# A state-space loop with a seventh slot, gate projections in other steps, and the two Silu functions in two places

**Profile.** The page is one execution under the profiler, slowest core; times in us unless marked ns, Lnnn a source line. Parts: engine busy times, 40 slices in busy tenths (PEclk is TensorE's granted clock), DMA queues, the critical chain, the costliest instruction groups (busy, mean ns, idle before and its releaser), DMA issues. The chain is left out here.

```text
span 4173.3 us, 44204 instructions
## 1 busy us (share of the span) xinstructions
PE 3555.9 (85%) x14682; PEld 2303.9 (55%) x14682; DVE 2709.0 (65%) x4020; ACT 1902.0 (46%) x2906; POOL 2356.4 (56%) x1270
## 2 busy tenths in 40 slices
PE   6999999881999977888988888888888867279998
PEld 3555555570666653555555555555555557256665
DVE  5555555377621116889999998999988896764111
ACT  3333333220211215777777777777777752022121
POOL 1111111000765514999999999999999990057553
PEclk8999999955999988889899999999998975579999
DMA  1010110160254441000000000000000005125443
GB/s 64 31 31 30 42 34 20 36 194 10 65 124 111 126 114 37 6 16 16 9 8 16 16 16 16 16 16 16 16 16 11 11 11 157 53 50 128 104 123 69
DMA packets 199866, 206.65 MB, mean 50 GB/s; under 512 B 40064, under 2 KB 186368, under 8 KB 199696
## 3 DMA queue, kind: packets, MB, share of 16 engines
q1 hardware_dynamic: 171024, 169.87, 13.0%
q0 software_dynamic: 28672, 34.63, 4.9%
HBM read 153.01 MB, written 51.45 MB: 49 GB/s over the span
## 5 line engine op out<-in xcount | busy, mean ns | idle before, releaser
L1439 POOL TENSOR_TENSOR b_hc<-b_du,b_b_all 128x1024 f32<-128x1024 f32 x512 | 1199.7, 2373 | 117.3 <-PE b_ps_y L1752 103.1
L1584 ACT ACTIVATE b_ps_a<-b_delta,b_a_log 128x512 f32<-128x512 f32 x1024 | 687.6, 690 | 255.2 <-DVE b_hc L1858 251.0
L1752 PEld LDWEIGHTS b_ps_y<-b_ident,b_hc 128*128 128x128 f32 x4096 | 546.9, 157 | 198.4 <-issue 88.5
L1858 DVE TENSOR_TENSOR_SCAN b_hc<-b_ps_a,b_carry,b_hc 128x512 f32<-128x512 f32 x512 | 624.4, 1265 | 45.5 <-ACT b_ps_a L1584 26.4
L1752 PE MATMUL b_ps_y<-b_ident,b_hc 128*128 128x128 f32 x4096 | 616.8, 300 | 32.8 <-POOL b_hc L1449 32.8
L1858 DVE TENSOR_TENSOR_SCAN b_hc<-b_ps_a,b_hc 128x512 f32<-128x512 f32 x512 | 607.6, 1214 | 49.8 <-ACT b_ps_a L1584 28.5
L1873 DVE TENSOR_TENSOR b_hc<-b_hc,b_ps_c 128x1024 f32<-128x1024 f32 x352 | 422.0, 1199 | 53.5 <-PE b_ps_c L1759 52.6
L231 POOL TENSOR_TENSOR a_sq<-a_hs 128x1024 f32<-128x1024 f32 x16 | 30.9, 1934 | 674.6 <-DVE a_hs L506 674.6
L1449 POOL TENSOR_TENSOR b_hc<-b_hc,b_c_some 128x1024 f32<-128x1024 f32 x160 | 379.6, 2372 | 7.2 <-DVE b_carry L1864 3.7
L370 PE MATMUL a_ring<-a_h,a_w_mlp 128*128 128x512 f32 x768 | 344.5, 597 | 5.7 <-DVE a_h L477 5.7
L837 ACT ACTIVATE f_hid<-f_ring,f_b 128x512 f32<-128x512 f32 x128 | 88.0, 687 | 361.5 <-PE f_ring L916 361.5
(11 more groups left out here) (381 smaller groups left out, 5855.4 us busy)
## 6 DMA issues: line engine op xcount, KB each, us to landing
f_w<-in_f_w SPq DMA_DIRECT2D x32, 1024.0 KB, 6.5
g_w<-in_f_w SPq DMA_DIRECT2D x32, 1024.0 KB, 6.6
b_xr<-x SPq DMA_DIRECT2D x17, 512.0 KB, 4.4
a_xt<-in_x SPq DMA_DIRECT2D x16, 512.0 KB, 3.8
a_xr<-in_x SPq DMA_DIRECT2D x16, 512.0 KB, 4.7
x<-a_yt SPq DMA_DIRECT2D x16, 512.0 KB, 3.2
f_xt<-x SPq DMA_DIRECT2D x16, 512.0 KB, 4.5
rows_tab<-f_xn SPq DMA_DIRECT2D x16, 512.0 KB, 3.2
```

The lines of the kernel that those rows point to most:

```text
L1439: eng.tensor_tensor(hc[:, u % RING], du[:, Hu % 2, 2 * i:2 * i + 2], b_all[:, n].unsqueeze(1).broadcast_to([P, 2, CH]), ALU.mult).then_inc ...
L1584: eng.activation(ps_a[:, q % BANKS], delta[:, H % 2, 2 * i + j], ACT.Exp, scale=a_log[:, 2 * i + j, n:n + 1]).then_inc(a_ready, 1)
L1752: mm = eng.matmul(ps_y[:, t, j * P:j * P + P], hc[:, m % RING, j, t * P:t * P + P], ident[:, :], start=False, stop=m % NS == NS - 1, is_tr ...
L1858: eng.tensor_tensor_scan(h, ps_a[:, (2 * m + j) % BANKS], h, first, ALU.mult, ALU.add).then_inc(scanned, 1)
```

**Timings so far.**

| | before |
|---|---|
| time, median of 3 (lowest to highest) | 4172.97 us (4169.9 to 4181.62) |
| profiled execution: its own time / its span | 4175.11 / 4173.3 us |
| mean granted TensorE clock | 0.889 |
| busy, share of the span: TensorE / VectorE / ScalarE / GpSimd | 85% / 65% / 46% / 56% |
| from 1687.4 to 3393.1 us (15 half batches), busy: TensorE / VectorE / ScalarE / GpSimd | 1476.56 / 1540.86 / 1258.91 / 1596.18 us of 1705.70 |
| one scan over 128x512, with and without a carry (L1858) | 1265 / 1214 ns |
| one product with the C row on VectorE (L1873) | 1199 ns |
| one decay on ScalarE (L1584) | 690 ns |
| one product on GpSimd (L1439) | 2373 ns |

**Computes.**

```python
x_in, res = jnp.split(x @ W_in, 2, axis=-1)
x_conv = silu(_causal_dw_conv(x_in, conv_w, conv_b))
dt, Bm, Cm = jnp.split(x_conv @ W_x, [DT_RANK, DT_RANK + N_STATE], axis=-1)
delta = jax.nn.softplus(dt @ W_dt + b_dt)
A = -jnp.exp(A_log)
# the selective scan over the tokens, for each feature d and state n:
h = exp(delta * A) * h + delta * Bm * x_conv
y = einsum('bdn,bn->bd', h, Cm) + x_conv * D
return (y * silu(res)) @ W_out
```

**Patch.** The ring gets a seventh slot. Two of the four gate projections move: number 2 from step 20 to 19, number 3 from step 21 to 24 (and to the other side bank). The function with both Silus becomes two functions, each with its own load of the table for Exp behind it: the gates' Silu at step 12, the Silu of the next half batch's x at step 17.

```diff
@@ -1192,7 +1192,7 @@
     NH = B * L // CH
     STEPS = 2 * NS
     LAST = NH * STEPS
-    RING = 6
+    RING = 7
     BANKS = 3
     BC = 2 * NS
     XD = 3 * BC + DTR
@@ -1211,8 +1211,8 @@
              6: (("b", 11, 0), ("project", 1, 1)), 7: (("b", 12, 1), ("convolve", 0, 0)), 8: (("c", 3, 1),),
              9: (("b", 13, 1), ("project", 2, 0)), 10: (("b", 14, 1), ("convolve", 1, 0)), 11: (("b", 15, 1),),
              12: (("c", 4, 1), ("project", 3, 0)), 13: (("convolve", 2, 1),), 15: (("convolve", 3, 0),),
-             17: (("gate", 0, 1),), 18: (("gate", 1, 0),), 20: (("xdbl", 0, 0), ("gate", 2, 1)), 21: (("gate", 3, 1),),
-             22: (("delta", 0, 1),), 23: (("delta", 1, 1),), 24: (("delta", 2, 1),), 25: (("b", 0, 1), ("delta", 3, 0)),
+             17: (("gate", 0, 1),), 18: (("gate", 1, 0),), 19: (("gate", 2, 1),), 20: (("xdbl", 0, 0),),
+             22: (("delta", 0, 1),), 23: (("delta", 1, 1),), 24: (("delta", 2, 1), ("gate", 3, 0)), 25: (("b", 0, 1), ("delta", 3, 0)),
              26: (("b", 1, 1), ("c", 0, 0)), 27: (("b", 2, 1), ("out", 0, 0)), 28: (("b", 3, 1), ("out", 1, 0)),
              29: (("b", 4, 1), ("out", 2, 0)), 30: (("b", 5, 1), ("out", 3, 0)), 31: (("c", 1, 1), ("c", 2, 0))}
     FIRST = (("turn", 0, 0), ("turn", 1, 1), ("project", 0, 0), ("convolve", 0, 1), ("project", 1, 0), ("convolve", 1, 1),
@@ -1507,15 +1507,15 @@
                         eng.wait_ge(times_c_pool, pool_before[STEPS * (G - 1) + NS + BY_POOL[k]] + 1)
                     eng.activation(c_some[:, k], src, ACT.Copy).then_inc(done, 1)
 
-            def silus(H):
-
-                if H + 1 < NH:
-                    wait_taken(eng, H + 1, "convolve", 3)
-                    eng.activation(tail[:, :, :], xin[:, :, CH:CH + PAD], ACT.Copy).then_inc(tail_saved, 1)
-                    eng.activation(xc[:, (H + 1) % 2], xc[:, (H + 1) % 2], ACT.Silu).then_inc(xc_ready, 1)
-                if H >= 0:
-                    wait_taken(eng, H, "gate", 3)
-                    eng.activation(sres[:, H % 2], sres[:, H % 2], ACT.Silu).then_inc(gates_ready, 1)
+            def silu_gates(H):
+                wait_taken(eng, H, "gate", 3)
+                eng.activation(sres[:, H % 2], sres[:, H % 2], ACT.Silu).then_inc(gates_ready, 1)
+                eng.preload_act_table_set("natural_log_exp_and_others")
+
+            def silu_xc(G):
+                wait_taken(eng, G, "convolve", 3)
+                eng.activation(tail[:, :, :], xin[:, :, CH:CH + PAD], ACT.Copy).then_inc(tail_saved, 1)
+                eng.activation(xc[:, G % 2], xc[:, G % 2], ACT.Silu).then_inc(xc_ready, 1)
                 eng.preload_act_table_set("natural_log_exp_and_others")
 
             def high(G):
@@ -1592,7 +1592,7 @@
             eng.wait_ge(setup, SETUP)
             for name, k, b in FIRST:
                 if name == "xdbl":
-                    silus(-1)
+                    silu_xc(0)
                     high(0)
                     middle(0)
                     continue
@@ -1627,8 +1627,10 @@
                         decay(q)
                 if H < NH and s == 9:
                     times_d(2 * H + 1)
-                if H < NH and s == 17:
-                    silus(H)
+                if H < NH and s == 12:
+                    silu_gates(H)
+                if H < NH - 1 and s == 17:
+                    silu_xc(H + 1)
                 if H < NH - 1:
                     if s == 22:
                         times_d(2 * H + 2)
```

**Estimate beforehand.** The prediction took VectorE's scans to set the pace in the state-space loop, with GpSimd close behind. Its terms summed to minus 2.7 us per half batch, times 16 minus 43 us: 4130 us, range 4085 to 4172.

**Effect.** About level: a run takes 0.48% more time than it did.

| | before | changed |
|---|---|---|
| time, median (lowest to highest), 8 runs each | 4171.66 us (4165.43 to 4181.62) | 4194.55 us (4182.46 to 4206.62) |
| ratio, 95% interval | | 1.0048 [1.0035, 1.0062] |
| profiled execution: its own time / its span | 4175.11 / 4173.3 us | 4193.44 / 4191.7 us |
| first decay to last gated product, profiled execution | 1614.1 to 3441.8 us | 1612.1 to 3460.6 us |

The changed kernel is 0.48% slower, 22.9 us. In the profiled executions the loop, from its first decay to its last gated product, grew from 1827.7 to 1848.5 us: 20.8 us, so the loss lies there.

The account below looks back on a forecast made before the run.

Parts of the forecast that it names:

- The stop at step 12 costs 2.3 us per half batch: State-space loop, step 12: ScalarE's added stop of some 7.0 us, 4.7 covered by three decay slots, adds 2.3 us per half batch.
- the gates found ready save 1.3: Gated product: with the gates' Silu at step 12 it finds them ready, minus 1.3 us per half batch.
- the shorter stop at step 17: ScalarE at step 17: the stop shrinks from 6.4 to about 4.5 us and should be hidden.
- the forecast had 7.0: ScalarE at step 12: two table loads and one Silu, 4.5 us, with a decay and two waiting copies some 7.0 us.
- the forecast had 4.7: VectorE at step 12: three decay slots cover four of its operations, about 4.7 us.
- the way to the other side: New stop also idles TensorE's next convolution: loss about 5 us per half batch, slot brings nothing, near 4195 us; slower 0.12.
- Moving the gate projections takes away 1.7 of VectorE's 7.0 us for decays and C rows: Steps 20 and 21: relieving TensorE, where ScalarE stood 4.0 us, removes 1.7 of VectorE's 7.0 us per half batch.
- The seventh slot removes 2.0 of 2.4 us: State-space loop: GpSimd runs one step further ahead, removing about 2.0 of VectorE's 2.4 us wait per half batch.

**Why the change is slower, and the prediction was wrong.**

The prediction was 4130 us, 43 us faster; the kernel took 4194.55 us, 23 us slower. **The main cause is the stop of ScalarE at step 12 that the second place for a Silu makes, and in it the two added table loads.** With both Silus back together at step 17 and the other two parts kept, the kernel took 4157.34 us, 37 us less and 0.3% faster than before. With the long function left at step 12 but replaced by a Copy that needs no table load, it took 4147.70 us, 47 us less. The Silus in two places alone, put into the kernel before, cost 33 us.

The profile of the changed kernel shows how the stop costs. TensorE stands 3.1 us behind it in each of 15 half batches, and in 11 of them its granted clock fell behind the gap, to 0.61 to 0.65 over the next 4.4 us; these took 115.7 to 116.9 us. Half batches 2, 4 and 6, where the clock stayed at 1.00 behind the same gap, took 112.4 to 112.9 us, hardly more than the 112.4 to 112.8 us (from half batch 2 on) of the kernel with both Silus back at step 17. So nearly all that the changed kernel loses against that one goes with the clock behind the gap. That is a comparison of half batches within traces; no run holds the clock up behind the gap, and why it fell in some half batches and not in others stays open.

Point by point, as the prediction put it:

- *The stop at step 12 costs 2.3 us per half batch, the gates found ready save 1.3.* The saving was right (1.26 us at step 19), and the shorter stop at step 17 was hidden, as forecast. The new stop was mis-sized: VectorE waits 3.3 us behind it, 2.5 us for the decay and the rest for C rows from TensorE. That the 2.5 us is close to the 2.3 forecast is luck: at the stop that begins at 2466.35 us the awaited decay ended 6.2 us after the start of the first load, where the forecast had 7.0 (its own parts, 4.5 us with a decay of 0.69 and two copies of 0.60, add up to 6.3), and VectorE had work for 3.7 us of it, where the forecast had 4.7. The step that failed is that only the decays were counted. TensorE also stood, 3.1 us at each stop, because the convolution of step 13 needs a side bank that ScalarE reads out behind its stop, and behind 11 of 15 such gaps its clock fell. The prediction named this as the way to the other side, near 4195 us, and gave it too little weight. That the number fits is partly luck: its terms, 5 us lost and nothing from the slot against 3.0 saved, add up to about 4205 us, and the waits behind the stop were 3.3 us and not 5. Net, this part cost 37 us instead of 16.
- *Moving the gate projections takes away 1.7 of VectorE's 7.0 us for decays and C rows.* This step failed most, by 28 us: forecast minus 27, measured plus 1 us with the Silus together (4156.08 with the seventh slot alone, 4157.34 with the moved projections too), and plus 20 us beside the split Silus (4174.15 against 4194.55). The relief at steps 21 to 25 came, 2.30 to 0.50 us per half batch. But projection 3 went to step 24, where the trace of the changed kernel shows TensorE at granted clock 0.50 (2507 to 2517 us; the trace before has 0.50 there too); it takes 3.78 us there instead of 1.88, ScalarE stands before its read-out with the decays behind, and VectorE got a new wait of 3.6 us at step 26. With projection 3 alone back that wait was 0.8 us, yet the kernel took 4189.14 us, only 5 us less, since the waits at the earlier steps came back; the other 15 us go with projection 2 at step 19, where TensorE waits for a bank behind ScalarE's stop of step 17. Why projection 2 costs this only beside the split Silus was not tried; the traces show that the clock fell behind TensorE's gap at step 13 in 6 half batches of 15 with both projections back, in 9 with projection 2 moved and in 11 with both moved (in three of the 6 it fell within the gap).
- *The seventh slot removes 2.0 of 2.4 us.* In the changed kernel the wait for GpSimd did fall to 0.3 us. What that is worth depends on the rest: alone, the slot made the kernel 16 us faster (4156.08 us), not the 32 forecast; put into the kernel that has only the two Silus split, it brought 31 us (4204.91 to 4174.15 us). In the six profiles with seven slots the wait for GpSimd is small where the waits at steps 26 to 30 are long: 0.2 to 0.5 us with 6.6 to 7.5 us there, where projection 3 runs at step 24, and 1.3 us with 4.4 to 4.5 us there, where it does not. So a part of it shifts rather than goes; that GpSimd catches up while VectorE waits for others is the likely reason, not shown by a run of its own.

The three parts one after another from 4171.7 us: the slot minus 16, the projections plus 1, the Silus plus 37, which is the 23 us measured. The parts act on each other, so another order shares it out otherwise: the Silus first plus 33, then the slot minus 31, then the projections plus 20.

On table switching, the Trainium skill says, in "ScalarE: Activation LUTs", section "Rules for kernel authors", to do all functions of one table set before changing to another. This case agrees: two Silus between one pair of loads against one Silus each between two pairs differ by 37 us over 16 half batches. The same page, section "What ACT_TABLE_LOAD costs", prices a switch at about 2.66 us, with a drain behind a load of 1283 ns. The load is 1283 ns here too, but the next instruction starts 0.02 us behind it; the measured 4.5 us of the stop (1.28 + 1.92 + 1.28) leave no room for such a drain.

**What to carry to other kernels.**

Splitting one long stop of an in-order engine into two adds time to that engine if each part needs its own table loads; here 6.4 us became twice 4.5. Compare each stop with what the buffers behind it cover at that place, here 3.7 us of VectorE's work. Count every consumer of the stopped engine, not only the one that sets the pace: a bank that it reads out late stops TensorE as well. Look at single half batches before averaging: here the mean hid two kinds, 3 us apart. And price work that moves to another step at the clock that the trace shows in that step, and by who stands in line behind its read-out.

**What the runs showed of the hardware.**

- TensorE stood 3.13 to 3.14 us in 15 half batches of the changed kernel, with a granted clock of 1.00 (2.4 GHz) in the gap. Behind 11 of the gaps the clock fell to 0.61 to 0.65 over the next 4.4 us, and behind one of these eight additions took 1.91 us instead of 1.04; behind four it stayed at 1.00. So a wait for another engine can be paid again behind its end, but was not each time.
- A table load took 1283 ns every time, with 0.02 us to the next function; without the two loads the same 1.9 us function at the same place caused VectorE no wait.
